# Gate stage and first GAT layer of a four-layer graph network, worked in column groups beside their gathers

### Which function is being tuned?

```python
def layernorm(x):                      # over the 64 features of a row
    return (x - mean(x)) / sqrt(var(x) + 1e-5)

def gate(h, gate_w, gate_b, src, dst):
    norm = clip(segment_sum(1, dst), 1) ** -0.5
    g = tanh(h[dst] @ gate_w[:64, 0] + h[src] @ gate_w[64:, 0] + gate_b[0])
    e = g * (norm[dst] * norm[src] * 0.5)
    return segment_sum(h[src] * e[:, None], dst)

def gat_layer(x, src, dst, W, a_s, a_d, b, concat):      # 2 heads of 64
    h = (x @ W).reshape(N, 2, 64)
    alpha_s, alpha_d = einsum('nhc,hc->nh', h, a_s), einsum('nhc,hc->nh', h, a_d)
    logits = leaky_relu(alpha_s[src] + alpha_d[dst], 0.2)
    e = exp(logits - segment_max(logits, dst)[dst])
    a = e / segment_sum(e, dst)[dst]
    out = segment_sum(h[src] * a[:, :, None], dst)
    return (out.reshape(N, 128) if concat else out.mean(axis=1)) + b

def gat(x, src, dst):                  # a self loop for each node is added
    return gat_layer(gat_layer(x, ..., W1, as1, ad1, b1, True), ..., W2, as2, ad2, b2, False)

def agnn(x, beta, row, col):           # softmax over each row's edges of beta * cosine
    xn = x * rsqrt(sum(x * x) + 1e-8)
    att = beta[0] * sum(xn[row] * xn[col])
    return segment_sum(segment_softmax(att, row)[:, None] * x[col], row)

def messages(x, src, dst, edge_attr, Wl, bl, Wn, bn):
    agg = segment_sum(relu(x[src] + edge_attr @ Wl + bl), dst)
    return (x + agg) @ Wn + bn

# x 100000 x 64 f32; src, dst 25000 indices, sorted by dst
x = layernorm(x + gate(x, ...))
x = layernorm(x + gat(x, src, dst))
x = layernorm(x + agnn(x, beta, src, dst))
x = layernorm(x + messages(x, src, dst, edge_attr_64, ...))
```

### What does the change do?

The scatter of the degree norm and its gather come first, before the gathers of x. The barrier between the node pass and the gate is gone: the gate's work on VectorE follows the node pass in the same block and goes over four groups of columns (5, 7, 7 and 6 blocks), each waiting only for its own gathers. The running sums start in each group where the group before ended. What a partition's first segment gets from the partition before is added at the end, to one row per partition, which is fetched and scattered once more. The first GAT layer has the same form, with a running softmax: maxima, masses and weighted sums are scans, and ScalarE scales the node's own row by 16 small instructions a block. The sort is cut in three parts: merges 1 to 8 behind the node pass, 9 and 10 in the first GAT layer, 11 to 15 in the second, where TensorE now projects the edge features before it serves the sort. The cosine stage uses the new groups, and every second scan of a row sum is waited for.

```diff
-GROUPS = (0, 10, 18, 22, 24, 25)
+GROUPS = (0, 5, 12, 19, 25)
...
+SCANS_BETWEEN = 2
...
             for f in range(D):
                 done = dve.tensor_tensor_scan(rows[:, :, f], cont[:, :], rows[:, :, f], 0.0, ALU.mult, ALU.add)
-            v.link(done)
+                if f % SCANS_BETWEEN == SCANS_BETWEEN - 1:
+                    v.link(done)
             carry_dve(dve, rows[:, J - 1, :], D, "sum", carry[:, :])
 
...
-        CUT = STEPS.index(("direct", SLOT_BITS - 1))
-        PARTS = ((0, CUT), (CUT, len(STEPS)))
+        CUTS = [0, STEPS.index(("direct", F_BITS + 1)), STEPS.index(("direct", F_BITS + 3)), len(STEPS)]
+        PARTS = list(zip(CUTS, CUTS[1:]))
...
-            @block.gpsimd
-            def _(g):
-                gather(g, xs, x, src_i, s_gx, range(*TAIL_STEPS))
-                tail_xs.place(g, s_gx)
-                gather(g, xs, x, src_i, s_gx, range(TAIL_STEPS[1], J))
-                gather_all(g, tail_xd, s_gx, dst_i)
-                scatter(g, NORM, norm_place, scat_i, J, s_sn)
-                g.wait_ge(s_sn, 16 * J)
-                gather_all(g, tail_np, s_gn, src_i)
-                g.wait_ge(s_gx, 2 * ALL)
-                g.wait_ge(s_gn, ALL)
-
...
+            @block.gpsimd
+            def _(g):
+                scatter(g, NORM, norm_place, scat_i, J, s_sn)
+                g.wait_ge(s_sn, 16 * J)
+                tail_xs.place(g, s_gx)
+                gather_all(g, tail_np, s_gn, src_i)
+                gather(g, xs, x, src_i, s_gx, range(START[1], J))
+                tail_xd.fetch(g)
+                for n, (start, end) in enumerate(groups):
+                    cols = range(start * NC, end * NC)
+                    gather(g, xd, x, dst_i, s_got[n], cols[0:TAIL_STEPS[0]])
+                    if n == 0:
+                        tail_xd.put_down(g)
+                        tail_xd.place(g, s_first)
+                    gather(g, xd, x, dst_i, s_got[n], cols[TAIL_STEPS[0]:])
                 for u in range(U):
-                    sp.wait_ge(s.stored[u], ROWS_DONE * ((ECH + 1 - u) // 2))
+                    g.wait_ge(s0.stored[u], ROWS_DONE * ((ECH + 1 - u) // 2))
+                g.indirect_dma_start(out=fetched, out_offset=None, in_=X1,
+                                     in_offset=bass.IndirectOffsetOnAxis(ap=first_i[:, :], axis=0)).then_inc(s_first, 16)
+                g.wait_ge(s0.row, ECH + 1)
+                g.indirect_dma_start(out=X1, out_offset=bass.IndirectOffsetOnAxis(ap=first_scat_i[:, :], axis=0), in_=first_x1, in_offset=None,
+                                     bounds_check=last_row(g, ROWS), oob_is_err=False).then_inc(s_first, 16)
...
+                def step(i):
+                    if i < ECH:
+                        c, t = slice(i * NC, i * NC + NC), ring[i % 4]
+                        mean = n_mean[i % 2]
+                        v.link(dve.tensor_tensor(t[:, :, :], xs[:, c, :], xd[:, c, :], ALU.add))
+                        v.link(dve.tensor_reduce(mean[:, :], t[:, :, :], AX, ALU.add))
+                        v.link(dve.tensor_scalar(mean[:, :], mean[:, :], -1.0 / D, None, ALU.mult))
+                        dve.tensor_tensor(t[:, :, :], t[:, :, :], wide(mean[:, :]), ALU.add).then_inc(s0.centred, 1)
+                    if 1 <= i <= ECH:
+                        j = i - 1
+                        dve.wait_ge(s0.squares, j + 1)
+                        dve.tensor_reduce(n_var[j % 2][:, :], n_sq[j % 2][:, :, :], AX, ALU.add).then_inc(s0.var, 1)
+                    if i >= 2:
+                        k = i - 2
+                        dve.wait_ge(s0.dev, k + 1)
+                        v.link(dve.reciprocal(n_r[k % 2][:, :], heads[1][:, k * NC:k * NC + NC]))
+                        if k >= 2:
+                            dve.wait_ge(s0.turned_sb, k - 1)
+                        dve.tensor_tensor(n_out[k % 2][:, :, :], ring[k % 4][:, :, :], wide(n_r[k % 2][:, :]), ALU.mult).then_inc(s0.x1, 1)
+
...
+                dve.wait_ge(s_gx, ALL)
+                dots(xs, 1, heads[1], (0, ECH))
+                dve.wait_ge(s_first, 16)
+                for n, (start, end) in enumerate(groups):
+                    a, b = start * NC, end * NC
+                    c = slice(a, b)
+                    dve.wait_ge(s_got[n], got_done(n, 1))
+                    dots(xd, 0, heads[0], (start, end))
+                    dve.tensor_tensor(heads[0][:, c], heads[0][:, c], heads[1][:, c], ALU.add).then_inc(s0.tanh_in, 1)
+                    dve.wait_ge(s0.tanh, n + 1)
+                    v.link(dve.scalar_tensor_tensor(heads[0][:, c], heads[0][:, c], 0.5, norm_d[:, c], ALU.mult, ALU.mult))
+                    v.link(dve.tensor_tensor(heads[0][:, c], heads[0][:, c], norm_place_src[:, c, 0], ALU.mult))
+                    for i in range(start, end):
+                        w = slice(i * NC, i * NC + NC)
+                        v.link(dve.tensor_tensor(xs[:, w, :], xs[:, w, :], wide(heads[0][:, w]), ALU.mult))
+                    for f in range(D):
+                        done = dve.tensor_tensor_scan(xs[:, c, f], cont[:, c], xs[:, c, f], xs[:, a - 1, f:f + 1] if a else 0.0, ALU.mult, ALU.add)
+                        if f % SCANS_BETWEEN == SCANS_BETWEEN - 1:
+                            v.link(done)
+                    for i in range(start, end):
+                        step(i)
+                step(ECH)
+                step(ECH + 1)
...
+        def running_softmax(dve, s, rows, at, n, sums, weigh):
+
+
+            a, b = (NC * c for c in groups[n])
+            c = slice(a, b)
+            for h in range(H):
+                done = dve.tensor_tensor(scales[:, 2 + h, c], rows[:, c, at + h], dens[h][:, c], ALU.add)
+            v.link(done)
+            for h in range(H):
+                done = dve.scalar_tensor_tensor(scales[:, 2 + h, c], scales[:, 2 + h, c], 0.2, scales[:, 2 + h, c], ALU.mult, ALU.max)
+            v.link(done)
+            for h in range(H):
+                done = dve.tensor_tensor_scan(peaks[:, h, a + 1:b + 1], pen_f[:, c], scales[:, 2 + h, c], peaks[:, h, a:a + 1], ALU.add, ALU.max)
+            v.link(done)
+            for h in range(H):
+                dve.tensor_tensor(scales[:, 2 + h, c], scales[:, 2 + h, c], peaks[:, h, a + 1:b + 1], ALU.subtract)
+                done = dve.tensor_tensor(scales[:, h, c], peaks[:, h, a:b], peaks[:, h, a + 1:b + 1], ALU.subtract)
+            v.link(done)
+            for h in range(H):
+                done = dve.scalar_tensor_tensor(scales[:, h, c], scales[:, h, c], 0.0, pen_f[:, c], ALU.min, ALU.add)
+            done.then_inc(s.args, 1)
+            dve.wait_ge(s.exps, 2 * n + 1)
+            for h in range(H):
+                done = dve.tensor_tensor_scan(masses[:, h, c], scales[:, h, c], scales[:, 2 + h, c], masses[:, h, a - 1:a] if a else 0.0, ALU.mult, ALU.add)
+            v.link(done)
+            for i in range(*groups[n]):
+                v.link(weigh(dve, slice(i * NC, i * NC + NC)))
+            for h in range(H):
+                for f in range(D):
+                    done = dve.tensor_tensor_scan(sums[h][:, c, f], scales[:, h, c], sums[h][:, c, f], sums[h][:, a - 1, f:f + 1] if a else 0.0, ALU.mult, ALU.add)
+                    if f % SCANS_BETWEEN == SCANS_BETWEEN - 1:
+                        v.link(done)
...
+        def merge_own(dve, s, n, share):
+
+
+            a, b = (NC * c for c in groups[n])
+            c, w = slice(a, b), slice(0, b - a)
+            for h in range(H):
+                done = dve.tensor_tensor(scales[:, 2 + h, c], peaks[:, h, a + 1:b + 1], selfs[h][:, c], ALU.max)
+            v.link(done)
+            for h in range(H):
+                dve.tensor_tensor(mixes[:, h, w], peaks[:, h, a + 1:b + 1], scales[:, 2 + h, c], ALU.subtract)
+                done = dve.tensor_tensor(mixes[:, 2 + h, w], selfs[h][:, c], scales[:, 2 + h, c], ALU.subtract)
+            done.then_inc(s.args, 1)
+            dve.wait_ge(s.exps, 2 * n + 2)
+            for h in range(H):
+                dve.tensor_copy(selfs[h][:, c], scales[:, 2 + h, c])
+                done = dve.tensor_tensor(scales[:, h, c], masses[:, h, c], mixes[:, h, w], ALU.mult)
+            v.link(done)
+            for h in range(H):
+                done = dve.tensor_tensor(scales[:, h, c], scales[:, h, c], mixes[:, 2 + h, w], ALU.add)
+            v.link(done)
+            for h in range(H):
+                done = dve.reciprocal(scales[:, 2 + h, c], scales[:, h, c])
+            v.link(done)
+            for k in range(2 * H):
+                done = dve.scalar_tensor_tensor(mixes[:, k, w], mixes[:, k, w], share, scales[:, 2 + k % H, c], ALU.mult, ALU.mult)
+            done.then_inc(s.args, 1)
...
+        def ends_in(dve, s, sums):
+
+
+            first_at(dve, lambda h: selfs[h][:, :], first_peak)
...
+            first_at(dve, lambda h: scales[:, h, :], first_mass)
...
+                own_logits(dve)
+                sort_resume_dve(dve)
```

(156 more changed lines are left out.)

489 lines of the change are left out of this document (273 added, 216 removed).

### Where does the old version spend its time?

How to read it: one execution, slowest core, us unless ns; L and a number is a source line. 1 busy time by engine, 2 the same in 40 slices (tenths; PEclk the granted TensorE clock), 3 DMA queues, 4 the chain that set the end, 5 groups by cost and what they waited for, 6 DMA issues and landing times. The chain is left out here.

```text
span 4717.9 us, 35071 instructions
## 1 busy us (share of the span) xinstructions
PE 1437.9 (30%) x5413; PEld 1244.8 (26%) x5413; DVE 2476.2 (52%) x5048; ACT 959.6 (20%) x2420; POOL 2857.0 (61%) x2507
## 2 busy tenths in 40 slices
PE   2888067772041002753400000000000067154121
PEld 2888057772030001542300000000000045143121
DVE  4565056661587848762078843334864434352453
ACT  1555034441020000210100011221000034123110
POOL 7777777777205760017750057777248877787687
PEclk8555555555555555555555555555555556556555
DMA  3666145542011100224403345554001145344011
GB/s 81 191 188 186 34 116 139 139 135 48 5 44 39 27 16 20 85 72 104 123 7 90 99 115 141 151 147 127 5 10 19 19 122 161 100 111 112 16 17 17
DMA packets 260931, 398.20 MB, mean 84 GB/s; under 512 B 98227, under 2 KB 104370, under 8 KB 260842
## 3 DMA queue, kind: packets, MB, share of 16 engines
q1 hardware_dynamic: 171022, 322.96, 22.6%
q0 software_dynamic: 89856, 74.77, 9.1%
HBM read 185.60 MB, written 212.64 MB: 84 GB/s over the span
## 5 line engine op out<-in xcount | busy, mean ns | idle before, releaser
L806 PE MATMUL banks<-ident,cross_in 125*2 125x125 f32 (+3 forms) x26 | 10.5, 405 | 2015.3 <-DVE cross_in L829 1366.4
L593 PE MATMUL banks<-node_w,x_t 65*125 65x200 f32 x1600 | 551.5, 536 | 0.0
L806 PEld LDWEIGHTS banks<-ident,cross_in 125*2 125x2 f32 (+3 forms) x26 | 3.0, 117 | 2019.9 <-DVE cross_in L829 1369.5
L593 PEld LDWEIGHTS banks<-node_w,x_t 65*125 65x125 f32 x1600 | 515.1, 330 | 3.9
L215 POOL DMA_INDIRECT edge_rows<-x_rows,src_i x400 | 414.7, 1037 | 127.8 <-issue 127.8
L273 POOL DMA_INDIRECT x_rows<-r_x,src_scat_i x200 | 258.3, 1291 | 120.4 <-issue 60.6
L273 POOL DMA_INDIRECT norm_rows<-edge_rows,scat_i x200 | 259.1, 1295 | 74.2 <-issue 74.2
L273 POOL DMA_INDIRECT out_dram<-n_out,scat_i x200 | 250.3, 1251 | 78.9 <-issue 60.7
L215 POOL DMA_INDIRECT edge_rows<-x_rows,dst_place_i x200 | 231.6, 1158 | 64.5 <-issue 64.5
L215 POOL DMA_INDIRECT edge_rows<-in_x_dram,src_i x200 | 221.8, 1109 | 69.1 <-issue 65.4
L636 DVE TENSOR_REDUCE n_var<-n_sq 125x8 f32<-125x512 f32 x125 | 85.6, 686 | 324.0 <-ACT n_sq L650 323.9
(11 more groups left out here) (346 smaller groups left out, 5045.9 us busy)
## 6 DMA issues: line engine op xcount, KB each, us to landing
h_rows<-r_h SPq DMA_DIRECT2D x125, 462.0 KB
x_rows<-r_x SPq DMA_DIRECT2D x125, 241.5 KB
x_rows<-r_x SPq DMA_DIRECT2D x125, 224.0 KB
r_x<-x_rows SPq DMA_DIRECT2D x125, 224.0 KB
x_rows<-n_out SPq DMA_DIRECT2D x125, 224.0 KB
n_in<-in_x_dram SPq DMA_DIRECT2D x100, 224.0 KB
n_c<-x_rows SPq DMA_DIRECT2D x100, 224.0 KB
out_dram<-n_out SPq DMA_DIRECT2D x100, 224.0 KB
```

The costliest lines, as they stand in the source:

```text
L593: done = pe.matmul(product[h][:, n // 2, n % 2, :], x_t[u][:, at:at + P], node_w[:, :], start=True, stop=True)
L806: pe.transpose(bank[0][0:cols, 0:rows], frm, ident[0:rows, 0:rows]).then_inc(s_tout, 1)
```

### How long did it take before?

| | |
|---|---|
| time, median of 3 runs | 4702.4 us (4695.83 to 4707.61) |
| the profiled execution | 4719.72 us, span 4717.9 us |
| TensorE busy | 1437.9 us, 30% |
| VectorE (DVE) busy | 2476.2 us, 52% |
| ScalarE (ACT) busy | 959.6 us, 20% |
| GpSimd (POOL) busy | 2857.0 us, 61% |

### What happened to the run time?

Faster: a run takes 5.4% less time than it did.

The kernel after takes 4454.34 us, the median of 4 runs (4447.5 to 4457.34), against 4705.0 us for the kernel before in the same comparison. The ratio is 0.9463, 95% interval 0.9438 to 0.9489: faster by 5.4%. The profiled execution has a span of 4455.5 us.

What follows compares the result with a forecast made beforehand. Stages in a chain: GpSimd paces beside the gathers, VectorE between them. 4702 - 160 (gate) - 160 (first layer) + 60 (second layer) + 20 (cosine) + 5 (scan links) = 4467 us, range 4385 to 4560.

Steps and rivals of the forecast that it cites:

- GpSimd's list of scatters and gathers ahead of the first layer ends near 1190 us: Before the gate: list of about 1,080 us is reordered, not shrunk, ending near 1190 us instead of 1222.
- What stays behind the last gather, up to the start of the first layer: Gate: six blocks at 6.4 us, scans 14, correction 30; gate ends about 1285 us instead of 1446, saving 160.
- The first layer at 470 to 500 us: First GAT layer: 649 us before; scans 117, 25 blocks 190, first wait 70; about 470 to 500, saving 160.
- The turns of 14 us a block: New loops: VectorE and ScalarE alternate block by block; with late sort costing 100, about 4715 us; slower had chance 0.03.
- The second layer 60 us longer: Second GAT layer: sort waits for TensorE's projection, about 187 us, ending near 340 us, past gathers at 281; plus 60.
- The cosine stage 20 us longer through its larger last group: Cosine stage: last group has six blocks instead of one; plus 20 us.
- Waits inside the scans at 5 us: Scans: links inside them were to add 5 us to the total.

### Why was the prediction right?

The range held and the main mechanism is the one that was forecast. Several terms of the sum missed, in opposite directions, and that the total came within 13 us is in part luck.

**The main cause.** The change overlaps VectorE's work of the gate stage and of the first GAT layer, column group by column group, with the gathers that feed it. That takes 122 us off the time up to the first layer (1321.4 us instead of 1443.2) and 171 us off the first layer (479.1 instead of 650.5). With VectorE made to wait for all four groups' gathers, and nothing else changed, the kernel took 4813.0 us: all of the gain is gone, and the new form by itself costs 29 and 24 us more than the old one. It pays for itself only through the overlap. The forecast was 4467 us and a range of 4385 to 4560; measured were 4454.3 us.

**That GpSimd's list of scatters and gathers ahead of the first layer ends near 1190 us: missed.** The prediction took 1080 us for the list, from 1.3 us a gather. The last gather went out at about 1232 us, 10 us later than in the kernel before. The list starts at 5 us and takes 1227 us. The page of the kernel before already has the scatter of the norm at 1.67 us a column:

```profile
L273 POOL DMA_INDIRECT norm_rows<-edge_rows,scat_i x200 | 259.1, 1295 | 74.2 <-issue 74.2
```

The page of the kernel after has what the list costs, busy time and idle time at issue:

```profile
L269 POOL DMA_INDIRECT norm_rows<-edge_rows,scat_i x200 | 257.7, 1288 | 80.0 <-issue 80.0
...
L211 POOL DMA_INDIRECT tops<-norm_rows,src_i x200 | 224.0, 1120 | 65.1 <-issue 65.1
...
L211 POOL DMA_INDIRECT edge_rows<-in_x_dram,dst_i x200 | 213.4, 1067 | 60.9 <-issue 60.9
```

That is 1.69 us for one column of the norm scatter, 1.45 us for one gather of norms and 1.37 us for one gather of the destination rows of x. So nothing was saved ahead of the gate, and the start of the first layer came at 1321 instead of 1285 us: 122 us saved, not 160.

**What stays behind the last gather, up to the start of the first layer: right.** Forecast were 95 us, though the terms given (38 us for six blocks, 14 for the scans, 30 for the correction of the first segments) add up to 82. Measured were 89: 42 for the six blocks, 18 for the scans, 28 for the correction.

**The first layer at 470 to 500 us: right in total, two terms missed in opposite directions.** Measured 479: 75 us until the first group, 364 us of groups, 40 us of ends. Within the groups the scans took 141 us, not 117, because of the waits inside them (without these they took 104). The 25 blocks took 159 us, not 190, or 6.4 us each where 7 to 8 were forecast: the first two of a group are 3.8 us apart, the later ones 6 to 8.4 us. That ScalarE paces them is borne out, as VectorE waited 96.5 us in 25 blocks for it. ScalarE's 16 small instructions took 3.9 us a block, where the forecast had 3.0 (0.19 us each). The turns of 14 us a block, under which the kernel would have ended slower, did not come.

**The second layer 60 us longer, as TensorE projects the edge features before it serves the sort: right, mis-sized.** Measured +46. VectorE waited 176.5 us in one piece for TensorE to finish the projection (187 were forecast) before the first turn of the sort, and sorted until 318 us into the stage, not 340. With the sort served first the kernel took 4429.1 us, and the stage shrank by 34 us.

**The cosine stage 20 us longer through its larger last group: wrong.** It did not change (1038.4 and 1038.0 us), and the new groups put into the kernel before gave a ratio of 1.0 (0.9985 to 1.0015). The step that failed is that VectorE has the last group's dot products still to do because it waited for their gathers. It does not wait: in the kernel before, VectorE is held by its pass over all rows until 3281 us, then computes the dot products until 3389 us on end; the last gather is issued at 3329 us, and by the time VectorE comes to the last columns they have landed.

**Waits inside the scans at 5 us: mis-sized, and incomplete.** Put into the kernel before, with its six row sums of 64 scans each, a wait behind every second scan cost 24.6 us (4728.6 against 4704.0), about 4 us a sum. The new kernel has three such sums left, about 12 us, and its own scans on top: the waits cost 36 us in the first layer and 4.5 us in the last group of the gate stage. That is some 53 us instead of 5, read by comparing its trace with that of the kernel without these waits. What the prediction did not see is what the waits do for GpSimd. Without them the new kernel was not faster but took 4476.5 us, 22 us more: three gathers of the gate stage were held for 8 to 12 us each, six of the first layer for 9 to 14 us, and VectorE waited 31 us longer for the latter. In the profiled execution of the kernel before, one such gather of 19.3 us is why the message stage is 14 us longer than after: with unbroken scans and no gather held, the new kernel had a message stage of 907.0 us, against 910.4 with the waits and 924.8 before. How often the kernel before has this gather is not known.

So the total came within 13 us of the forecast because terms missed in opposite directions, which is luck. Between the profiled executions the sum forecast 235 us less and 262 were measured: 38 less than forecast at the gate, but 11 more in the first layer, 14 in the second, 20 in the cosine stage and 19 in the message stage, where 5 us of loss were forecast and 14 of gain came.

### What carries over to other kernels?

Splitting a stage by columns costs instructions; it pays when the engine that works waits for transfers that arrive in the same order. What is left is then set by the slower of the two, and the last group comes on top. Ask of each stage which of the two it is: here the gate became bound by GpSimd's issue (89 us are left behind its last gather) and the first layer by VectorE's scans (141 us) and its turn-taking with ScalarE, 6.4 us a block. Work moved under someone else's wait must also be served in time: the sort had room beside 282 us of gathers, but stood 176 us behind a queue of TensorE's work that nobody needed yet. A wait inserted to let another engine through has a price of its own: here it cost about as much in the first layer as the held gathers did, and it paid only in the gate stage.

### What did the runs show of the hardware?

A gather of GpSimd can be held for a whole run of VectorE instructions. Beside 64 scans without a wait between them, gathers took 8 to 14 us in the new kernel and 19.3 us in the old one, where 1.0 to 1.5 us is usual, and ended with the last scan. Others beside the same scans went through at 1.0 to 1.3 us, and one run of 64 scans beside gathers held none. With a wait behind every second scan no gather took over 1.54 us, in the old kernel and in the new. What picks the gather that is caught was not tried. The Trainium skill, page "SBUF — State Buffer", section "Who interferes with whom", says that a VectorE instruction with two SBUF inputs contends with a GpSimd instruction that reads SBUF, over ports that are an exclusive lock, held for the whole instruction. The scans have two SBUF inputs, and gathers are held; but the trace differs in the length, since the hold of 12.4 us spans some fifty scans (64 of them took 14.7 us) and not one instruction, and most gathers beside such scans were not held at all. That these ports are the cause of the holds is shown by no run here.

TensorE's granted clock did not set the pace of the node pass. The stretch from 100 to 800 us in the kernel after, and then in the run that serves the sort first:

```profile
100.00:800.00 700.00, 621.04 (x2091) 590.25 (x2091) 423.51 (x866) 383.19 (x1042) 539.90 (x456) 0.50 0.59 167
```

```profile
100.00:800.00 700.00, 621.73 (x2094) 590.21 (x2094) 421.99 (x866) 384.14 (x1045) 538.32 (x455) 1.00 0.60 167
```

The clock is at 0.50 (1.2 GHz) in one and 1.00 (2.4 GHz) in the other, the matmul records are 2091 and 2094, and the first layer starts at 1321.4 and 1321.5 us. TensorE shows 89% busy in both, by ends that are modelled, so that share is not evidence that a faster array would help here.
